# Multi-head attention over 40 fields: projections in plain fp32 64-row tiles, scores in 32-row tiles, attend in 64x64 tiles

### What is the reference?

```python
# x: 2048 x 40 x 64 fp32, HEADS = 4, ATT = 32, OUT = 128
q = (einsum('bfe,oe->bfo', x, Wq) + bq).reshape(B, F, H, D)
k = (einsum('bfe,oe->bfo', x, Wk) + bk).reshape(B, F, H, D)
v = (einsum('bfe,oe->bfo', x, Wv) + bv).reshape(B, F, H, D)
att = softmax(einsum('bfhd,bghd->bhfg', q, k) / sqrt(64), axis=-1)
out = einsum('bhfg,bghd->bfhd', att, v).reshape(B, F, H * D)
y = relu(out + einsum('bfe,oe->bfo', x, Wr) + br)
```

### What was edited?

Inputs come padded, each group as 4 slots of 104 columns with two items per slot, once in rows 0 to 63 and once in rows 64 to 127 with the items paired differently. Projections are plain fp32 matmuls of 64 rows: q and v from the low rows, k and r from the high rows. All splitting of x and w, its buffers and the block forms are gone. The bias of q is added by VectorE and that of k by ScalarE as they leave PSUM, those of v and r as one row by VectorE with the residual. Scores are 32 products of 32 rows and 40 x 40, attend 32 products of 40 rows and 40 x 33. Waits per half of a group become waits per group, the special order of the last group goes away, and the key maxima move from the start of the next round to the end of the same one.

```diff
 # TensorE
-project(o_bank[:, bank, 0:TOK], w_first[:, columns], tokens(x_high[:, n % XB]), 0)
-project(o_bank[:, bank, 0:TOK], w_second[:, columns], tokens(x_low[:, n % XB]), 1).then_inc(made, 1)
+nc.tensor.matmul(o_bank[:, 0, 0:TOK], w[LOW, 0:OUT], tokens(x[LOW, n]), ...).then_inc(q_made, 1)
+nc.tensor.matmul(o_bank[:, 1, 0:TOK], w[HIGH, 0:OUT], tokens(x[HIGH, n]), ...).then_inc(k_made, 1)
 # scores
-for stack in range(STACKS):
-    for m in range(MEMBERS):
-        mm = nc.tensor.matmul(s_buf[n % 2][HALF * m:HALF * m + FIELDS, j, SCORES * side:SCORES * (side + 1)],
-                              kT[:, n % 2, FIELDS * b:FIELDS * (b + 1)], q_bd[:, n % 2, b]..., ...)
+for pair in range(HEADS // 2):
+    for member in range(MEMBERS):
+        if pair == 1:
+            pe.wait_ge(first_heads_made, MEMBERS * n + member + 1)
+        for slot in range(SLOTS):
+            for t in range(2):
+                rows = slice(DIM * (2 * pair + t), DIM * (2 * pair + t + 1))
+                at = FIELDS * (SLOTS * pair + slot)
+                mm = nc.tensor.matmul(s_buf[n % 2][HALF * member:HALF * member + FIELDS, t, at:at + FIELDS],
+                                      kT[rows, n % 2, k_at:k_at + FIELDS], qT[rows, n % 2, q_at:q_at + FIELDS], ...)
+        if pair == 0:
+            mm.then_inc(first_heads_made, 1)
 # values and residual
-for i in range(PAIRS):
-    project(vr_bank[:, i], x_high[:, n % XB, columns], w_first[:, W_V:W_ALL], 0)
-    mm = project(vr_bank[:, i], x_low[:, n % XB, columns], w_second[:, W_V:W_ALL], 1)
+for slot in range(SLOTS):
+    mv = nc.tensor.matmul(v_bank[0:PAIR, slot], x[LOW, n, two], w[LOW, OUT:2 * OUT], ...)
+    mr = nc.tensor.matmul(r_bank[0:PAIR, slot], x[HIGH, n, two], w[HIGH, OUT:2 * OUT], ...)
 # attend(n): waits v_ready, and q_ready and k_ready of group n + 3
+for t in range(2):
+    pe.wait_ge(p_ready, 2 * n + t + 1)
+    for pair in range(HEADS // 2):
+        for twin in range(TWINS):
+            for side in range(SIDES):
+                for member in range(MEMBERS):
+                    rows = slice(HALF * member, HALF * member + FIELDS)
+                    mm = nc.tensor.matmul(o_bank[HALF * side:HALF * side + FIELDS, member, to:to + VW],
+                                          pT[rows, n % 2, t, at:at + FIELDS], v[rows, n % VB, slot, h], ...)
 # ScalarE: 4 copies to v_bd, 1 to res and 2 to q_bd become
+nc.scalar.activation(kT[:, n % 2], o_bank[:, 1, 0:TOK], ACT.Identity, bias=bias_columns[:, 1:2]).then_inc(k_ready, 1)
+nc.scalar.copy(v[:, n % VB]...[:, :, 0:DIM], v_bank[:]...).then_inc(v_ready, 1)
 # ScalarE's round: values(n-1), keys(n), relu(n-5), swap_maxima(n-1), exponentials(n-2)
 # VectorE: x_high, 2 copies to q_bd and 1 to kT become
+nc.vector.tensor_scalar(qT[:, n % 2], o_bank[:, 0, 0:TOK], bias_columns[:, 0:1], None, ALU.add).then_inc(q_ready, 1)
+nc.vector.tensor_tensor(res[:, n % RB]..., r_bank[:], bias_row[:]..., ALU.add).then_inc(r_ready, 1)
 # normalise: one reciprocal of 128x16 and one multiply of 128x512, where there were two of half the size each
 # VectorE's round
+residual(n - 1); queries(n); max_of_quadrants(n - 1); normalise(n - 3); max_of_keys(n - 1)
 # TensorE's round
+queries_and_keys(n); scores(n - 1); attend(n - 3); shift(n - 2); values_and_residual(n)
 # GpSimd: low_part is gone; diagonals and add_residual stay
```

More of the change, by code:

```diff
@@ L66, in sem @@
             return ctx.enter_context(nc.semaphore(name))
[L70 to L75, removed]
+        w = sb("w", [P, 2 * OUT])
+        bias_raw = sb("bias_raw", [P, 2 * OUT])
+        bias_row = sb("bias_row", [P, OUT])
+        bias_columns = sb("bias_columns", [P, 2])
         consts = sb("consts", [P, C_ALL])
@@ L238, in _ @@
[L238 to L247, removed]
@@ L248, in _ @@
-            pool.wait_ge(picks_ready, 2)
[L249 to L255, removed]
+            pool.memset(v[:].rearrange("k n s h d -> k (n s h) d")[:, :, DIM:VW], 1.0).then_inc(ones_set, 1)
+            pool.wait_ge(picks_ready, 2)
@@ L257, in _, with keys @@
+            for n in range(ROUNDS):
+                if exists(n - 2):
+                    diagonals(n - 2)
+                if exists(n - 4):
+                    add_residual(n - 4)
         @block.scalar
         def _(act):
-            def queries(n):
-                act.wait_ge(q_made, n + 1)
+            def keys(n):
+                act.wait_ge(k_made, n + 1)
                 if n >= 2:
                     act.wait_ge(scores_made, n - 1)
-                for h in ACT_HEADS:
-                    rows = slice(DIM * h, DIM * (h + 1))
-                    nc.scalar.copy(q_bd[rows, n % 2, :, h], o_bank[rows, 0, 0:TOK].rearrange("d (b f) -> d b f", f=FIELDS)).then_inc(q_by_act, 1)
@@ L284, in swap_maxima, with values @@
+            def values(n):
+                act.wait_ge(v_made, n + 1)
+                if n >= VB:
+                    act.wait_ge(o_made, n - VB + 1)
+                nc.scalar.copy(v[:, n % VB].rearrange("k s h d -> k (s h) d")[:, :, 0:DIM],
+                               v_bank[:].rearrange("k s (h d) -> k (s h) d", d=DIM)).then_inc(v_ready, 1)
             def swap_maxima(n):
@@ L296, in exponentials @@
                 if n >= 2:
[L298 to L301, removed]
+                    act.wait_ge(o_made, n - 1)
+                for t in range(2):
+                    act.wait_ge(shifted, 2 * n + t + 1)
+                    nc.scalar.activation(pT[:, n % 2, t], s_buf[n % 2][:, t, 0:TOK], ACT.Exp, scale=SCALE).then_inc(p_ready, 1)
             def relu(n):
@@ L306, in relu @@
                     act.wait_ge(y_stored[n % YB], 16 * SIDES * (n // YB))
-                if n < LAST:
-                    act.wait_ge(sum_ready, n + 1)
-                    nc.scalar.activation(y_rows[:, n % YB], y_sum[:, n % 3], ACT.Relu).then_inc(y_ready, 1)
-                else:
-                    for j in range(2):
-                        act.wait_ge(last_sum_ready, j + 1)
-                        done = nc.scalar.activation(y_rows[:, n % YB, half(j)], y_sum[:, n % 3, half(j)], ACT.Relu)
-                    done.then_inc(y_ready, 1)
@@ L327, in _ @@
-            nc.scalar.copy(tokens(x_high[:, 0]), by_pair(x_raw[:, 0])).then_inc(x_rounded, 1)
-            nc.scalar.copy(w_second[0:HALF], w_raw[0:HALF]).then_inc(w_ready, 1)
-            clear_queries(1)
-            for n in range(GROUPS):
-                if 1 <= n < LAG_ATTEND:
-                    values_and_residual(n - LAG_SCORES)
-                if exists(n):
-                    queries(n)
-                if n < VB:
-                    if n == 0:
-                        act.wait_ge(const_loaded, 16)
-                    act.wait_ge(v_cleared, n + 1)
-                    for m in range(MEMBERS):
-                        rows = slice(HALF * m, HALF * (m + 1))
-                        nc.scalar.copy(v_bd[rows, n, :, :, m, DIM],
-                                       consts[rows, C_REAL:C_REAL + 1].unsqueeze(2).to_broadcast([HALF, STACKS, HEADS])).then_inc(sums_set, 1)
-                if n - LAG_SCORES == LAST:
-                    swap_maxima(LAST)
-                    exponentials(n - LAG_SHIFT)
-                if exists(n - LAG_SCORES) and n >= LAG_ATTEND:
-                    values_and_residual(n - LAG_SCORES)
-                if exists(n - LAG_SCORES) and n - LAG_SCORES < LAST:
-                    swap_maxima(n - LAG_SCORES)
-                if exists(n - LAG_SHIFT) and n - LAG_SHIFT != LAST - 1:
-                    exponentials(n - LAG_SHIFT)
-                if exists(n - LAG_STORE):
-                    relu(n - LAG_STORE)
@@ new lines, in relu @@
+                act.wait_ge(sum_ready, n + 1)
+                nc.scalar.activation(y_rows[:, n % YB], y_sum[:, n % 3], ACT.Relu).then_inc(y_ready, 1)
+            act.wait_ge(columns_loaded, 16)
+            for n in range(ROUNDS):
+                if exists(n - 1):
+                    values(n - 1)
+                if exists(n):
+                    keys(n)
+                if exists(n - 5):
+                    relu(n - 5)
+                if exists(n - 1):
+                    swap_maxima(n - 1)
+                if exists(n - 2):
+                    exponentials(n - 2)
@@ L400, in set_up_late, with queries @@
                                           consts[:, C_MEMBER + member:C_MEMBER + member + 1].to_broadcast([P, FIELDS])).then_inc(picks_ready, 1)
-            def queries_and_keys(n):
+            def queries(n):
                 dve.wait_ge(q_made, n + 1)
@@ L406, in queries_and_keys, with residual @@
                     dve.wait_ge(scores_made, n - 1)
-                for h in DVE_HEADS:
-                    rows = slice(DIM * h, DIM * (h + 1))
-                    nc.vector.tensor_copy(q_bd[rows, n % 2, :, h], o_bank[rows, 0, 0:TOK].rearrange("d (b f) -> d b f", f=FIELDS)).then_inc(qk_by_dve, 1)
-                dve.wait_ge(k_made, n + 1)
-                nc.vector.tensor_copy(kT[:, n % 2], o_bank[:, 1, 0:TOK]).then_inc(qk_by_dve, 1)
```

(173 more changed lines are left out.)

192 lines of the change are left out of this document (59 added, 133 removed).

### What does the profiler show before the change?

How to read it: one execution, slowest core, us unless ns; L and a number is a source line. 1 busy time by engine, 2 the same in 40 slices (tenths; PEclk the granted TensorE clock), 3 DMA queues, 4 the chain that set the end, 5 groups by cost and what they waited for, 6 DMA issues and landing times.

```text
span 170.3 us, 5595 instructions; the slowest of 8 cores (168.3 to 170.3 us)
## 1 busy us (share of the span) xinstructions
PE 145.8 (86%) x1995; PEld 120.6 (71%) x1995; DVE 142.9 (84%) x432; ACT 150.4 (88%) x397; POOL 116.8 (69%) x119
## 2 busy tenths in 40 slices
PE   7279899999999999999999999999999999996860
PEld 2077677788777777777877777777788777774750
DVE  3788899889888889888898888998889888887761
ACT  5538998899999999999999999999999999999591
POOL 7654558877777777788777777778877777744760
PEclk9957999999999999999999999999999999999997
DMA  3999800011100011111111001111111100111113
GB/s 71 241 315 354 332 28 4 4 38 44 38 30 20 30 44 40 42 38 42 38 42 35 24 26 42 38 42 38 42 38 38 42 25 27 35 42 38 42 62 133
DMA packets 4459, 11.29 MB, mean 66 GB/s; under 512 B 912, under 2 KB 1168, under 8 KB 4176
## 3 DMA queue, kind: packets, MB, share of 16 engines
q1 hardware_dynamic: 4432, 10.93, 20.3%
HBM read 5.69 MB, written 5.24 MB: 64 GB/s over the span
## 4 chain that ended last, share of the span: by engine, by line
ACT 29%; issue 26%; POOL 22%; DVE 11%; PE 6%; DMA 3%; POOLq 0%; SPq 0%; ACTq 0%; DVEq 0%
POOL y_sum L225 11%; ACT v_bd L277 9%; POOL x_low L205 8%; ACT pT L301 6%; ACT q_bd L267 4%; ACT m_swap L293 4%; ACT y_rows L309 3%; POOL m_diag L216 3%; DMA w_raw<-w_in 3%; ACT res L282 2%; DVE m_split L430 2%; PE o_bank L553 2%; DVE s_buf L425 2%; PE s_buf L512 2%; PE vr_bank L473 1%
## 5 line engine op out<-in xcount | busy, mean ns | idle before, releaser
L216 POOL TENSOR_TENSOR m_diag<-m_split,ident 128x640 bf16<-128x640 bf16 x32 | 43.9, 1372 | 40.6 <-DVE m_split L430 40.6
L277 ACT COPY v_bd<-vr_bank 64x256 f32<-64x256 f32 x128 | 47.7, 372 | 4.0 <-PE vr_bank L473 0.9
L473 PE MATMUL vr_bank<-w_first,x_high 128*128 128x256 f32 x128 | 34.7, 304 | 11.2 <-ACT res L282 11.2
L512 PE MATMUL s_buf<-q_bd,kT 128*40 128x160 f32 x512 | 41.6, 305 | 1.6 <-ACT pT L301 1.6
L225 POOL TENSOR_TENSOR y_sum<-res,y_att 128x512 f32<-128x512 f32 x31 | 39.4, 1271 | 2.5 <-DVE y_att L441 0.3
L473 PEld LDWEIGHTS vr_bank<-w_first,x_high 128*128 128x128 f32 x128 | 24.6, 192 | 19.5 <-ACT v_bd L277 16.0
L409 DVE COPY q_bd<-o_bank 32x320 f32<-32x320 f32 x64 | 31.5, 493 | 7.9 <-PE o_bank L473 6.8
L553 PE MATMUL o_bank<-v_bd,pT 128*40 128x66 f32 x1024 | 35.6, 221 | 1.2 <-ACT pT L301 0.5
L512 PEld LDWEIGHTS s_buf<-q_bd,kT 128*40 128x40 f32 x512 | 29.0, 117 | 10.5 <-issue 5.9
L553 PEld LDWEIGHTS o_bank<-v_bd,pT 128*40 128x40 f32 x1024 | 33.7, 117 | 3.0 <-issue 1.2
L473 PE MATMUL vr_bank<-w_second,x_low 128*128 128x256 f32 x128 | 32.3, 285 | 0.0
(11 more groups left out here) (45 smaller groups left out, 131.0 us busy)
## 6 DMA issues: line engine op xcount, KB each, us to landing
y<-y_rows SPq DMA_DIRECT2D x64, 80.0 KB
x_raw<-xT_in SPq DMA_DIRECT2D x1, 2560.0 KB, 18.2
x_raw<-xT_in SPq DMA_DIRECT2D x1, 1280.0 KB, 11.4
x_raw<-xT_in SPq DMA_DIRECT2D x1, 640.0 KB, 7.7
x_raw<-xT_in SPq DMA_DIRECT2D x2, 160.0 KB, 4.3
x_raw<-xT_in SPq DMA_DIRECT2D x1, 320.0 KB, 5.3
w_raw<-w_in SPq DMA_DIRECT2D x1, 256.0 KB, 4.7
bias_raw<-bias_in SPq DMA_DIRECT2D x1, 160.0 KB, 4.4
```

The lines of the kernel that those rows point to most:

```text
L216: pool.tensor_tensor(m_diag[:], m_split[:, n % 2].unsqueeze(2).to_broadcast([P, BLOCKS, QUAD]), ident[:].unsqueeze(1).to_broadcast([P, BLO ...
L277: nc.scalar.copy(v_bd[HALF * m:HALF * (m + 1), n % VB, side::SIDES, :, m, 0:DIM], vr_bank[HALF * side:HALF * (side + 1), m::MEMBERS, 0:OUT ...
L473: return nc.tensor.matmul(to, lhs, rhs, start=(part == 0), stop=(part == 1), skip_group_check=True)
L512: mm = nc.tensor.matmul(s_buf[n % 2][HALF * m:HALF * m + FIELDS, j, SCORES * side:SCORES * (side + 1)], kT[:, n % 2, FIELDS * b:FIELDS * ( ...
```

### How fast was the old version?

| | before |
|---|---|
| median of 3 runs | 171.57 us |
| profiled execution, its own time | 172.13 us |
| its span (slowest core, core 5) | 170.3 us |
| spans of the 8 cores | 168.3 to 170.3 us |
| busy: PE / DVE / ACT / POOL | 145.8 / 142.9 / 150.4 / 116.8 us |
| ACT instructions, 60 to 140 us, mean each | q_bd 416 ns, m_swap 168, pT 436, y_rows 635 (128x512) |
| DVE instructions, 60 to 140 us, mean each | q_bd 493 ns, reciprocal 183, key maxima 177, 168 and 2 x 173 |
| POOL instructions, 60 to 140 us, mean each | m_diag 1395 ns, y_sum 1271, x_low 859 |

### What did the forecast say?

The prediction took a loop through VectorE and attend, over the shared q/k and attention output bank, to bound each group at 4.15 us; 32 × 4.15 + 19 = 152, plus 1.5, gave 153.5 us, range 146 to 165.

### Faster or slower?

Slower: a run takes 7.5% more time than it did.

The changed kernel takes 184.5 us (the three fast runs 184.4 to 184.8; the three in which some cores lag behind, 189.5 to 197.9) against 171.6 before: ratio 1.075, 95% interval 1.072 to 1.078. It is slower, by 13 us. The profiled execution took 193.9 us because one core (core 6) was far behind the others; so what follows is read on core 1, and core 6 only where it is named. Core 1 is the quickest of the eight, span 174.5 us; the median is 177 us.

A forecast was written before the change was run, and what follows sets the result against it.

The forecast's parts named there:

- ScalarE and VectorE relieved: Per group, ScalarE falls to 2.9 us and no longer binds; VectorE's passes sum to 3.6 us.
- The residual and the multiply over 512 elements: VectorE passes, each put at about 0.69 us by the slope of 256- and 320-element passes.
- the queries: VectorE gains one pass over q at 0.49 us a group.
- the reciprocal: VectorE's reciprocal, put at 0.19 us within its 3.6 us a group.
- the keys: ScalarE's two q copies become one pass over k, about 0.43 us a group.
- TensorE's work: Scores 1.1 us and 32 attend products 1.1 us a group, by the chip's pace before.
- a loop through VectorE: Normalise, key maxima, residual, queries, attend, two handovers: 4.05 us, taken as 4.15 with the wait between score tiles.
- a loop through TensorE: Normalise, projections about 0.5, scores 1.1, attend 1.1: 3.7 us a group, below the VectorE loop.
- 32 x 4.15 us: Whole run: group pace times 32, plus 19 us, gives span 152; 1.5 more gives 153.5 us.
- The start: At the beginning of the run no inputs are split, worth about 3 us.
- The end: The shortened last group goes back to the plain order, about 2.5 us lost.
- The other side: Small row tiles cost TensorE twice, or its clock falls: 200 us, half of that 175; slower 0.08.

### Why was the prediction wrong?

The main cause of the measured outcome: TensorE's instruction stream grew from 3,990 to 9,616 weight loads and matmuls (16 to 38 transfers of about 256 instructions), and at full clock it ran dry. On the 8 cores that made 65 pauses over 0.5 us from 30 to 155 us, each ending 1.2 to 1.6 us after such a transfer had landed, and with them 24 falls of the clock to 1.2 GHz. Left alone, a group of 8 batch items took 3.93 us; the average was 4.66 to 4.93 us on seven cores and 5.44 on the slowest, against 4.71 to 4.73 before. With the score and attend operands in bf16, which halves the instructions of these products in the same tiles, the kernel took 137.4 us, without clock falls in the middle of the run; with the same bf16 products each issued twice, 181.0 us, with 77 pauses and 41 falls. The changed kernel took 184.5 us, the one before 171.6.

Point by point, with 153.5 us forecast (146 to 165):

- ScalarE and VectorE relieved: right. ScalarE was to fall to 2.9 us a group, and was busy 46.5 of 80 us instead of 76.3. The residual and the multiply over 512 elements were put at 0.69 us each and took 0.691 and 0.692; the queries took 0.541 instead of 0.49, the reciprocal 0.254 instead of 0.19, the keys 0.527 instead of 0.43.
- TensorE's work, put at 1.1 us a group for the scores and 1.1 for attend (the product of the exponentials and the values): mis-sized in its parts. "32 attend products, 1.1 us by the chip's pace before" took the 32 matmul records of a group for 32 products, when they were 16: an fp32 product leaves two records. The new group has 64 records for scores and 64 for attend. At the old pace of 33 ns that would have been 2.1 us each. In row tiles they took 1.19 and 0.74 us, 18.6 and 11.6 ns a pair (weight load and matmul); the two errors nearly cancelled, which was luck.
- The pace, 4.15 us a group by a loop through VectorE (normalise, key maxima, residual, queries, then attend): the wrong limit. The groups without a pause at full clock took 3.93, set by TensorE, whose pieces fill them: projections of queries and keys 0.64, scores 1.19, attend 0.74, the subtraction of the maxima 0.41, values and residual 0.96. The forecast looked at a loop through TensorE of 3.7 us, but never added up all that TensorE does. The loop through VectorE did not bind, with attend at 0.74 us instead of 1.1; with bf16 operands, where attend takes 0.31 us and VectorE does set the pace, a group took 3.46 us.
- The step that failed is the one from that pace to the time, 32 x 4.15 us. It had no term for the supply of instructions and took full clock as given. Even on the quickest core, with a span of 174.5 us, the groups 3 to 28 took 4.66 us on average, against 4.72 before on the same core. The 0.73 us over 3.93 are 18 us in these 25 groups: 5.3 us of pauses over 0.5 us and 1.8 of pauses of 0.15 to 0.5 us; by an estimate 6 us more from 14.5 us at half clock, as a group took 6.77 us on the core that stayed there; the other 5 us were not traced.
- The start, forecast 3 us shorter: on the same core the quadrant maxima of group 3 came at 31.3 us instead of 26.8. On every core TensorE paused once for 2.6 to 4.8 us before 25 to 28 us, while the inputs were still loading, and each of these pauses also ended 1.25 to 1.42 us after an instruction transfer had landed; the clock was at half for 7 to 20 us around or behind them. With the bf16 operands and the same inputs the same maxima came at 22 to 24 us on the eight cores. The end took 12.3 us from the last maxima, not 11.4. The row shows the pause of this core.

```profile
27.16 0.54 PE L389 MATMUL r_bank<-w,x 64*104 64x128 f32 x1 [2.59 <-issue]
```

- The cores drew apart: their spans were 168.3 to 170.3 us before, but 172.6 to 182.7 in a run of 184.5 us after, and the slowest counts. Pauses and falls do not come alike on all.
- The other side was named as small tiles at twice the cost, or a falling clock, 175 to 200 us, with a chance of 0.08 of getting slower. The measured time lies in it and the clock did fall, but no cause was named for the fall, and it was not the tiles: in the same small tiles with half the instructions it stayed at 1.00 in the middle of the run, and with full rows the kernel took 201.0 us, since a score pair then took 32 ns instead of 18.6.

That idle time is enough to drop the clock, without missing instructions, was shown by putting pauses of 1.12 us into the 137.4 us kernel with a semaphore: five of them made it 152.6 us, and 26 of the 35 counted over the cores had a fall of the clock behind them.

Open: why core 6 in the profiled run, after one pause of 1.04 us, stayed at 0.50 from 80 to 135 us with TensorE busy throughout; what limits the spacing of instruction transfers; and at what pace the pauses end: 3.6 us for a block of 256 instructions gave 43 of them, 4.4 us 7, 4.6 us none. A wait that slowed the changed kernel to 4.21 us a group left 43 pauses and gave 183.7 to 193.3 us, no clear change; so it is also not shown that pacing TensorE alone can win the time back. The start was not tested by itself.

### What carries over to other kernels?

Count matmul records, not calls: an fp32 product is two pairs of instructions, and a split into many small tiles multiplies them. Hold the number of instructions of an engine against the time in which it is to use them, and look in the trace at the q8 transfers and at idle time put down to "issue"; at 3.3 to 3.6 us for 256 instructions TensorE paused here, and at 4.4 us hardly any more. Put-in pauses of 1.12 us on TensorE cost 15.2 us for 5.6 us of idle time, so count a pause at nearly three times its length where the clock falls behind it.

### What did the runs show of the hardware?

- TensorE's instructions come in blocks of 16 KB, about 256 instructions, with landings 3.25 us apart at the least away from the ends of any run. After a landing 1.1 to 1.6 us pass before a dry TensorE goes on (142 pauses in two kernels).
- The granted clock falls to 0.50 after single idle times of 0.76 to 1.39 us, mostly for 3.4 us, but not after each; about 0.4 us of idle time in every group, before the change, never did it from 30 to 150 us. Core 6 stayed at 0.50 for 54 us with TensorE recorded busy throughout. The first row is one such wait before the change, the second is core 6 after it:

```profile
95.19 0.35 PE L473 MATMUL vr_bank<-w_first,x_high 128*128 128x256 f32 x1 [0.39 <-ACT res L282]
...
80.00:134.00 54.00, 54.00 (x1205) 42.29 (x1203) 28.34 (x71) 21.83 (x56) 19.47 (x16) 0.50 0.08 28
```

- Narrow fp32 products of 40 columns take 18.6 ns a pair in 32-row tiles and 32 ns over 128 rows; of 33 columns, 11.6 ns in 64x64 tiles.
